# Attention rounds run as one stream, and exponentials normalised in place in SBUF

## The edit

All engines go through one unbroken sequence of units across the rounds. TensorE starts the scores two units ahead and the transposes one ahead, and this holds over the end of a round too. Scores of old and new keys lie side by side in one buffer of two PSUM banks; one masking instruction over all 544 works there in place (before: a copy of the new scores, one mask of 128 and one of 416, all into SBUF). The exponential goes from PSUM to SBUF, and the normalisation there in place has no accumulated sum any more. One copy of 512 columns replaces two of 256. The six projections sit in units 0 to 5, the output product of the round before in units 6 to 15, one or two heads in each, and the turning of the next queries in units 8 to 12; the rotated and turned tiles have double buffers (qT, oT), and y is stored a round later. The diff, cut to its core:

```diff
+    FROM, TURNED = 512 - KEYS1, 768
+    ps_s = [pb(f"ps_s{i}", [P, 1024], F32) for i in range(2)]
...
+    TURN_AT = {8: 0, 9: 1, 10: 2, 11: 3, 12: 4}
+    OUT_AT = {6: (0, 2), 7: (2, 4), 8: (4, 5), 9: (5, 7), 10: (7, 8), 11: (8, 10), 12: (10, 11), 13: (11, 13), 14: (13, 14), 15: (14, 16)}
+    PLACE_AT = {0: (0, 1), 4: (0, 2), 8: (0, 3), 13: (1, 0)}
...
+            def load_new(r, a):
+
+                wait(e, weighed, UNITS * (r - 1) + HKH * (a + 1))
+                e.wait_ge(raw_copied, NT * (r + 1))
+                e.dma_start(v_new[P - S:P, a, :], v_raw[S * a:S * a + S, :]).then_inc(dma_vn[a], 16)
...
+                    if b < 2 and not first(r):
+                        load_new(r, b + 2)
+                    if b == 1 and first(r):
+                        for a in range(GB):
+                            e.wait_ge(raw_copied, NT)
+                            e.dma_start(v_new[P - S:P, a, :], v_raw[S * a:S * a + S, :]).then_inc(dma_vn[a], 16)
+                    if b == 1 and not first(r) and not is_(r, 1):
+                        e.wait_ge(y_copied, r - 1)
+                        e.dma_start(y_d[bass.ds(r - 2, 1), :, :].rearrange("a p n -> (a p) n"), y_sb[:, :]).then_inc(dma_y, 16)
+                    if b >= 2 and not last(r):
+                        load_new(r + 1, b - 2)
 
...
                 rotate(r + 1, 0, lambda: load_v(r, 2))
+                rotate(r + 1, 1)
                 load_v(r, 3)
-                rotate(r + 1, 1)
-                load_rows(r + 1)
-                load_v(r + 1, 0)
 
                 e.wait_ge(raw_copied, NT * (r + 2))
                 if xg is not None:
                     load_x(xg)
                 if weights:
                     load_w(1)
+                load_rows(r + 1)
+                load_v(r + 1, 0)
                 load_v(r + 1, 1)
...
+                if k0 == 0:
+                    if t == 0:
+                        e.wait_ge(dma_x, 16 * (r + 1))
+                        wait(e, q_copied, NQT * r)
+                    if t == 1:
+                        wait(e, y_copied, r - 2)
+                    if is_(r, 0) or is_(r, GROUPS):
+                        e.wait_ge(dma_wqkv[1 if is_(r, GROUPS) else 0][t], 16)
+                    if t >= 2:
+                        e.wait_ge(summed, NQT * r + t - 1)
+                for k in range(k0, k1):
+                    m = e.matmul(ps_t[bank_of(t)][:, :], xT[:, k, :], wqkv[:, k, 512 * t:512 * t + 512], start=k == 0, stop=k == KC - 1)
+                if k1 == KC:
+                    m.then_inc(projected, 1)
+
...
+                e.wait_ge(rope_step, STEPS * r + STEPS1 if t < 3 else STEPS * (r + 1))
                 if t == 0:
...
+                    e.wait_ge(q_copied, NQT * r + t)
+                for h in range(4):
+                    m = e.transpose(ps_t[1][:, h * P:(h + 1) * P], rot[:, 4 * t + h, :], ident[:, :])
+                m.then_inc(q_turned, 1)
...
-                    wait(e, new_copied, GB * r + b)
-                    for i in range(HKH):
-                        m = e.matmul(ps_new[:, i * KEYS2:(i + 1) * KEYS2], qT[:, i, b, :, :].rearrange("p r s -> p (r s)"),
-                                     k_sb[:, b % 2, PAGES1:NPP + 1, i, :], start=True, stop=True)
-                    m.then_inc(new_scored, 1)
-                wait(e, masked, n - 1)
-                e.matmul(ps_s[u % 2][:, 0:KEYS1], qT[:, h, b, :, :].rearrange("p r s -> p (r s)"), k_sb[:, b % 2, 0:PAGES1, h, :],
-                         start=True, stop=True).then_inc(scored, 1)
+                wait(e, normed, n - 1)
+                wait(e, p_copied_v, n - 1)
+                q = qT[:, i, h, b, :, :].rearrange("p r s -> p (r s)")
+                e.matmul(ps_s[u % 2][:, FROM:512], q, k_sb[:, b % 2, 0:PAGES1, h, :], start=True, stop=True)
...
             def turn_p(r, u):
                 n = UNITS * r + u
                 e.wait_ge(normed, n + 1)
-                wait(e, p_copied_a, 2 * n)
+                wait(e, p_copied_a, n)
+                wait(e, p_copied_v, n - 1)
                 for c in range(LC):
                     e.transpose(ps_pT[:, c * P:(c + 1) * P], p_sb[:, u % 2, c * P:(c + 1) * P], ident[:, :])
-                wait(e, p_copied_v, n)
-                e.transpose(ps_pTn[:, 0:P], p_sb[:, u % 2, KEYS - P:KEYS], ident[:, :]).then_inc(p_turned, 1)
...
                 wait(e, o_copied, n)
+                e.wait_ge(p_copied_a, n + 1)
                 for c in range(LC):
-                    if c % 2 == 0:
-                        e.wait_ge(p_copied_a, 2 * n + 1 + c // 2)
                     e.matmul(ps_oT[:, :], v_sb[:, b % 2, c, h * D:(h + 1) * D], pT[:, u % 2, c, :], start=c == 0, stop=False)
...
-            def body(r):
-                turn_q(r, range(EARLY, NQT))
-                if not first(r):
-                    if is_(r, GROUPS + 1):
-                        e.wait_ge(dma_wo[1], 16)
-                    out_product(r - 1, 0, OUT_FIRST)
-                e.wait_ge(q_copied, NQT * (r + 1))
-                score(r, 0)
-                score(r, 1)
-                if not first(r):
-                    out_product(r - 1, OUT_FIRST, HQH)
-                turn_p(r, 0)
+            def body(r, i):
                 for u in range(UNITS):
-                    if u in TILE_AT and not last(r):
-                        project(r + 1, TILE_AT.index(u))
-                    if u + 2 < UNITS:
-                        score(r, u + 2)
-                    if u == UNITS - 1 and not last(r):
-                        turn_q(r + 1, range(EARLY))
+                    h0, h1 = (u, u + 1) if last(r) else OUT_AT[u] if u in OUT_AT else (0, 0)
+                    if ahead(r, u, 2) is not None:
+                        score(*ahead(r, u, 2), i if u + 2 < UNITS else 1 - i)
+                    if u < NT and not last(r):
+                        project(r + 1, u, 0, 2)
+                    if h0 < h1 and not first(r):
+                        out_product(r - 1, 1 - i, h0, h0 + 1)
+                    if u in TURN_AT and not last(r):
+                        turn_q(r + 1, TURN_AT[u])
+                    if ahead(r, u, 1) is not None:
+                        turn_p(*ahead(r, u, 1))
+                    if u < NT and not last(r):
+                        project(r + 1, u, 2, KC)
+                    if h0 + 1 < h1 and not first(r):
+                        out_product(r - 1, 1 - i, h0 + 1, h1)
                     weigh(r, u)
-                    if u + 1 < UNITS:
-                        turn_p(r, u + 1)
...
-                    wait(e, summed, NQT * r + max(t - 1, 0))
-                    e.activation(sq[:, t % 2, :], ps_t[bank_of(t)][:, :], ACT.Square).then_inc(squared, 1)
                     e.activation(raw[:, 4 * t:4 * t + 4, :], ps_t[bank_of(t)][:, :].rearrange("p (h d) -> p h d", h=4), ACT.Copy).then_inc(raw_copied, 1)
+                    e.wait_ge(raw_copied, NT * r + t + 1)
+                    e.activation(ps_t[bank_of(t)][:, :], ps_t[bank_of(t)][:, :], ACT.Square).then_inc(squared, 1)
...
-                e.activation(p_sb[:, u % 2, :], s_sb[:, u % 2, :], ACT.Exp, bias=nmax[:, u % 2:u % 2 + 1], scale=-1.0,
+                e.activation(p_sb[:, u % 2, :], scores(u), ACT.Exp, bias=nmax[:, u % 2:u % 2 + 1], scale=-1.0,
...
-                for c in (0, 2):
-                    e.activation(pT[:, u % 2, c:c + 2, :], ps_pT[:, c * P:(c + 2) * P].rearrange("p (c n) -> p c n", c=2), ACT.Copy).then_inc(p_copied_a, 1)
-
...
+            def body(r, i):
                 for u in range(UNITS):
-                    if u in TILE_AT and not last(r):
-                        raw_copy(r + 1, TILE_AT.index(u))
-                    if u in (1, 4):
-                        place(r, 2 if u == 1 else 3)
-                    if u + 2 < UNITS:
-                        exp(r, u + 2)
-                    if u == UNITS - 1 and not last(r):
-                        copy_q(r + 1, range(EARLY))
-                    copy_oT(r, u)
-                    if u + 1 < UNITS:
-                        copy_pT(r, u + 1)
+                    if u > 0:
+                        copy_oT(r, u - 1, i)
+                    elif not first(r):
+                        copy_oT(r - 1, UNITS - 1, 1 - i)
+                        if not is_(r, 1):
+                            copy_y(r - 2)
+                    if 1 <= u <= NT and not last(r):
+                        raw_copy(r + 1, u - 1)
+                    if u in PLACE_AT and not (last(r) and PLACE_AT[u][0]):
+                        place(r + PLACE_AT[u][0], PLACE_AT[u][1])
+                    if ahead(r, u, 2) is not None:
+                        exp(*ahead(r, u, 2))
+                    if ahead(r, u, 1) is not None:
+                        copy_pT(*ahead(r, u, 1))
+                    if u in TURN_AT and not last(r):
+                        copy_q(r + 1, TURN_AT[u], 1 - i)
...
+                e.tensor_tensor_reduce(out=scores(u), in0=scores(u), in1=mask[:, b % 2, :], scale=-SCALE, scalar=3e38,
```

(202 more changed lines are left out.)

64 lines of the change are left out of this document (14 added, 50 removed).

## The computation

```python
q = rope(rmsnorm(x @ Wq.T))                     # B, S, 32, 128
k = rope(rmsnorm(x @ Wk.T)); v = x @ Wv.T       # B, S, 8, 128
k_all = concat(k_cache[block_table], k)         # 512 + 32 keys
v_all = concat(v_cache[block_table], v)
scores = where(valid, q @ k_all.T / sqrt(128), -1e30)
o = softmax(scores) @ v_all
x = x + ffn(o @ Wo.T)                           # the layers behind it follow
```

## Where the time went without the edit

| what | before |
|---|---|
| time, median of 3 runs (lowest to highest) | 3607.36 us (3607.23 to 3616.62) |
| the profiled execution's own time; its span | 3613.5 us; 3611.8 us |
| busy: TensorE, VectorE, ScalarE, GpSimd | 3158.9 (87%), 1880.3 (52%), 1279.0 (35%), 1555.9 us (43%) |
| projections (L289), 32 rounds x 6 tiles | 693.6 us |
| output product (L313), 32 rounds x 16 heads | 449.9 us |
| pieces of the masks on 128 new keys (L512), 512 of them | 311.5 us |

### Profiler output for the unedited kernel

One profiled execution on the slowest core, in us unless ns is written; L12 is line 12 of the kernel. 1 busy time (PEld: TensorE's weight loads), 2 busy tenths in 40 slices (PEclk: granted clock), 3 DMA queues, 4 the chain that ended last, 5 costly groups with the idle time before them and its releaser, 6 DMA issues. The chain is left out here.

```text
span 3611.8 us, 66862 instructions
## 1 busy us (share of the span) xinstructions
PE 3158.9 (87%) x15256; PEld 2064.7 (57%) x15264; DVE 1880.3 (52%) x5577; ACT 1279.0 (35%) x3527; POOL 1555.9 (43%) x1335
## 2 busy tenths in 40 slices
PE   3599999999999999899999999999999986888887
PEld 2355666666666666566666666666566654545544
DVE  4255555555555555455555555555555553555655
ACT  1243343434343443343333343344333431222221
POOL 8444444444444444554444454555545541010000
PEclk8799999999999999999999999999999997999998
DMA  6633333333333333543333333333333334111110
GB/s 221 221 91 107 106 109 106 108 106 106 105 105 105 105 105 107 175 150 106 106 105 106 106 107 106 106 106 107 107 106 106 106 109 139 56 39 27 48 34 12
DMA packets 416407, 378.31 MB, mean 105 GB/s; under 512 B 83459, under 2 KB 347795, under 8 KB 415156
## 3 DMA queue, kind: packets, MB, share of 16 engines
q1 hardware_dynamic: 364676, 200.64, 18.9%
q0 software_dynamic: 50640, 174.92, 15.4%
q10 hardware_dynamic: 864, 0.63, 0.1%
HBM read 341.75 MB, written 25.85 MB: 102 GB/s over the span
## 5 line engine op out<-in xcount | busy, mean ns | idle before, releaser
L418 ACT ACTIVATE p_sb<-s_sb,nmax 128x544 f32<-128x544 f32 x512 | 383.2, 748 | 1080.3 <-DVE nmax L517 996.1
L356 PEld LDWEIGHTS ps_oT<-pT,v_sb 128*128 128x128 f32 x4096 | 527.5, 195 | 394.2 <-ACT pT L426 207.5
L289 PE MATMUL ps_t<-wqkv,xT 128*128 128x512 f32 x1536 | 693.6, 595 | 7.1 <-DMA xT<-x1T_scratch 7.1
L356 PE MATMUL ps_oT<-pT,v_sb 128*128 128x128 f32 x4096 | 579.5, 285 | 137.4 <-ACT pT L426 101.8
L183 POOL DMA_INDIRECT v_sb<-in_v_rows_w,v_row x512 | 498.7, 974 | 284.6 <-issue 127.3
L517 DVE CUSTOM_DVE_ANT_0 s_sb<-ps_s,mask,nmax_new 128x416 f32<-128x416 f32 x512 | 333.2, 651 | 306.0 <-PE ps_s L330 224.1
L330 PE MATMUL ps_s<-k_sb,qT 128*128 128x416 f32 x1024 | 455.5, 533 | 0.0
L313 PE MATMUL ps_t<-wo,oT 128*128 128x512 f32 x1024 | 449.9, 592 | 0.4 <-ACT oT L434 0.4
L289 PEld LDWEIGHTS ps_t<-wqkv,xT 128*128 128x128 f32 x1536 | 278.6, 191 | 287.2 <-issue 279.9
L198 POOL TENSOR_SCALAR ss<-ss 128x12 f32<-128x12 f32 x64 | 12.9, 201 | 973.5 <-DVE ss L495 971.0
L533 DVE TENSOR_SCALAR_CACHE_REDUCE p_sb<-p_sb,rinv 128x544 f32<-128x544 f32 x512 | 398.9, 779 | 18.0
(11 more groups left out here) (223 smaller groups left out, 4327.2 us busy)
## 6 DMA issues: line engine op xcount, KB each, us to landing
k_sb<-in_kT SPq DMA_DIRECT2D x2048, 64.0 KB
xT<-x1T_scratch POOLq DMA_DIRECT2D x32, 256.0 KB
tab<-rope_scratch POOLq DMA_DIRECT2D x32, 256.0 KB
v_sb<-in_v_rows_w,v_row POOLq DMA_INDIRECT x512
wo<-in_wo_w POOLq DMA_DIRECT2D x2, 4096.0 KB, 13.2
v_new<-v_raw SPq DMA_DIRECT2D x128, 64.0 KB
y_scratch<-y_sb SPq DMA_DIRECT2D x32, 256.0 KB
wqkv<-in_wqkv_w SPq DMA_DIRECT2D x6, 1024.0 KB, 12.6
```

The lines of the kernel that those rows point to most:

```text
L289: m = e.matmul(ps_t[bank_of(t)][:, :], xT[:, k, :], wqkv[:, k, 512 * t:512 * t + 512], start=k == 0, stop=k == KC - 1)
L356: e.matmul(ps_oT[:, :], v_sb[:, b % 2, c, h * D:(h + 1) * D], pT[:, u % 2, c, :], start=c == 0, stop=False)
L418: e.activation(p_sb[:, u % 2, :], s_sb[:, u % 2, :], ACT.Exp, bias=nmax[:, u % 2:u % 2 + 1], scale=-1.0, accum_out=rsum[:, u % 2:u % 2 + 1 ...
```

## Timing with the edit

The edit cost 5.1% of the run time.

The kernel after takes 3794.79 us (median of 8 runs, 3789.53 to 3798.66), the kernel before beside it 3610.64 us: a ratio of 1.0512 with an interval of 1.05 to 1.0523. The change makes the kernel 5% slower.

A forecast was written before the change was run, and what follows sets the result against it. TensorE was taken to bound the rounds. A round was to fall from 89.3 to about 84.5 us, 4.8 less, about 150 us over 31 rounds, with embedding and tail unchanged: 3455 us, between 3395 and 3545 us.

The forecast's parts named there:

- What bounds a round: In the rounds: TensorE bounds, but not fully, working 82.0 us of each 89.3 us round, with 7.3 us idle.
- the 117.0 us before the product with the values: TensorE's idle time there in the 2500 us stretch, 87.5 us of it ended by the copy of the transposed probabilities.
- TensorE's work and the order of units: In a round: TensorE's columns stay, only their order moves; a round lasts about 84.5 us, 4.8 less than before.
- The serial loop from score to score: Score to next score: about 4.4 us; units with one head lose some 0.6 us each, a round about 2.5 us.
- The masks and the copy that VectorE is spared: On VectorE: separate masks and the copy of the new scores count for nothing while TensorE bounds.
- The way to a slower kernel: Units 6 to 15: loop stretched to 5.5 us, round 94 us, kernel about 3755 us; chance of slower 0.08.

## Looking back

### Why the prediction was wrong

The forecast was 3455 us, between 3395 and 3545 us: faster, because TensorE was taken for the limit of a round with 7.3 us of idle time to win back. The kernel took 3794.79 us, 184 us more than before, because the change put a store that waits for a late result ahead of key loads on SyncE's queue, which was already the limit: with the stores put behind the loads alone it took 3605.62 us. Point by point:

**What bounds a round: this step failed.** It was said that TensorE bounds the rounds, by its 82.0 us of work in a round of 89.3 us. The limit was SyncE. It reads 64 page numbers and issues 64 key loads a round, in order, and this takes 87.9 us in the kernel before, with 8.9 us of waiting in 2500 us. A queue that hardly ever waits, while others wait for what it brings, sets the pace. With one read of a page number in place of 16 for each sequence, so that all 16 loads fetch one page, the kernel before fell from 3616.36 to 3514.08 us. The sign was in the trace before the change, in TensorE's waits for key pages over the 2500 us (us in all, times, longest):

```profile
PE ps_new L326 <- DMA k_sb<-in_kT: 73.1, 27, 4.2
```

The prediction did not name them: beyond the 117.0 us before the product with the values it put the idle time down to where units or rounds begin. With SyncE setting the pace, TensorE's other idle time was no reserve; taking it away only moved the waiting. In the changed kernel with the stores behind the loads, where nothing waits before the product with the values any more, the waits for keys are 131.8 us in 2500, and the time is that of the kernel before.

**What the change does to the limit: this was overlooked, and it is the main cause of the outcome.** The store of the next round's new values now stands between the key loads of the third and the fourth sequence. The prediction's sum has no term for it. The store waits until the last projection tile is copied, in unit 6. In this time SyncE, which has nothing to spare, reads and issues nothing: 6.4 us a round, over some 30 rounds about 190 us, against 184 us measured. With the two stores moved behind the last key load, and all else of the change kept, the kernel took 3605.62 us, 0.9966 of the kernel before. The loss can't be caught up later in the round, because it closes a ring. One store begins at 875.90 us; 45.7 us later, after 32 reads and 32 loads, the first scores of the next round start (921.65); the projections that this round of scores brings with it let the next store go at 969.97, 48.3 us later. That ring is 94 us long, longer than SyncE's stream alone (87.4 us in this round) or TensorE's work alone (2179.24 us in 26.1 rounds, 83.4 us). Two rows of TensorE after the change show its end (start, duration, and in brackets the wait), and a third how long the same scores take without a wait:

```profile
897.02 1.37 PE L358 MATMUL ps_s<-k_sb,qT 128*128 128x416 f32 x2 [3.10 <-DMA k_sb<-in_kT]
...
921.65 1.73 PE L358 MATMUL ps_s<-k_sb,qT 128*128 128x416 f32 x2 [5.71 <-DMA k_sb<-in_kT]
...
926.79 0.94 PE L358 MATMUL ps_s<-k_sb,qT 128*128 128x416 f32 x2
```

**TensorE's work and the order of units: right, once SyncE is out of the way.** It was forecast that the new order leaves a round 82.0 us of TensorE's work and 2.5 us of idle time, 84.5 us. With one read of a page number for each sequence, all its loads fetching one page, a round of the changed kernel took 82.9 us and the whole 3413.11 us. The work was 79.7 us, and the wait for VectorE's copy 2.7 us; the waits for keys were gone, and before the product with the values 1.2 us were left in 2300.

**The serial loop from score to score: right in size, irrelevant to the outcome.** It was forecast that the next score, which has to wait for VectorE's copy behind the norm, loses about 2.5 us a round; 2.7 us were measured with one read for each sequence. In the kernel as changed this wait is 33.4 us of 2500; opening the loop, by putting the copy ahead of the norm, gave 3784.27 us.

**The masks and the copy that VectorE is spared were given no time: consistent with the traces.** VectorE's busy time fell from 1880.3 to 1534.7 us while the kernel grew slower.

**The way to a slower kernel: a near time for a wrong reason.** It was said that masking in place, or GpSimd beside the norm, could stretch the loop to 5.5 us and give 3755 us. GpSimd does stretch single norms, to as much as 3.14 us where 0.78 was the bound of the forecast (under what the runs showed of the hardware), but TensorE's wait on the loop stayed at 33.4 us of 2500. What gave 3795 us was a wait on the queue that issues the loads.

### What to carry to other kernels

Before an engine with 92% of busy time is called the limit, lay the queues that issue transfers along a round as well, with their reads of indices and their issue time, and ask which of them has no wait left. A store that waits for a late result must not stand ahead of loads on a queue that is nearly full; put it behind them, as here (another queue was not tried). And fewer index reads on the queue that sets the pace can be worth as much as a better order on the engine that looks full: with one read for each sequence the kernel before gained 102 us without any change to its order, though with keys from one page, which also makes the loads cheaper to issue; the new order then gave 101 us more.

### What the runs showed of the hardware

In the kernel after, a read of a page number into a register costs about 0.66 us of SyncE's time (10.6 us for 16, with the register work that goes with each), more than the 0.57 us of one key load's issue (9.2 us for 16). The Trainium skill, on its page "DMA: Bandwidth & Descriptors", section "Latency and other measured facts", gives about 600 ns as the floor of a `tensor_load`. The 0.66 us here lie near it, but no run shows that these reads are of that kind.

These reads look like idle time: 45.8 of the 93.7 us of a round are gaps in the timeline. The Trainium skill, on its page "Perfetto Trace Analysis", section 'What "DMA-bound" means', tells a kernel bound by its issuing sequencer by a track that is solid with DMA slices. Here SyncE's stream set the pace too, as the runs with fewer reads show, but its slices fill only 40.9 us (38.3 + 2.6) of the 93.7: a track with gaps does not rule this limit out.

After a wait for keys TensorE does not run at its full clock at once. Three stretches around one wait, the first of them the wait itself (length, busy time of each engine, then the granted clock third from the end):

```profile
916.00:921.60 5.60, 0.00 (x0) 0.00 (x0) 0.86 (x3) 0.69 (x3) 0.00 (x0) 0.97 0.44 125
921.60:926.00 4.40, 4.35 (x16) 2.83 (x16) 1.02 (x4) 1.05 (x3) 0.00 (x0) 0.65 0.01 1
926.00:931.00 5.00, 5.00 (x30) 3.56 (x29) 2.59 (x8) 1.92 (x5) 0.00 (x0) 1.00 0.01 3
```

In the 4.4 us behind an idle stretch of 5.6 us the granted clock was 0.65 on the mean, between the two levels of 1.2 and 2.4 GHz, and the scores took 1.73 us instead of 0.94. So a long wait such as this one costs somewhat more than its length. Where the waits for keys were taken away, with one read for each sequence in the kernel after, the clock in the rounds was 1.00 (0.98 in the kernel before), and a round's TensorE work was 79.7 us, not the 82.0 of the kernel before; so that run took 3413.11 us where 3460 was expected. Not all of this is the clock: with one read for each sequence the kernel before, at a clock of 1.00 too, had 2132.68 us of TensorE's work in 26.5 rounds, 80.5 us a round.

VectorE's norm, which lost its accumulated sum, did not get cheaper on the mean: 779 ns before, 798 ns after. But the mean hides two cases. All norms in 400 to 2900 us, before and after (shortest, median and longest in ns, then the first and last start):

```profile
L533 DVE TENSOR_SCALAR_CACHE_REDUCE p_sb<-p_sb,rinv x448: 778/779/783, 403.3 to 2899.0; 128x544 f32<-128x544 f32 x150
L546 DVE TENSOR_SCALAR p_sb<-p_sb,rinv x418: 502/504/3137, 405.3 to 2898.6; 128x544 f32<-128x544 f32 x140
```

By the timelines from 400 to 2700 us, 240 norms of the kernel after ran with no TENSOR_TENSOR of GpSimd beside them and took 0.50 us on the mean; 144 had one beside them and took 1.28 us, the longest 3.14. In the kernel before, the norm with the sum took 0.78 us in either case. So the norm without the sum is faster alone, and loses this beside such work of GpSimd.
